# Attention on 32-row tiles, with turned scores and the exponential written into the operand of PV

**Trace summary.** The page is one execution under the profiler, slowest core; times in us unless marked ns, Lnnn a source line. Parts: engine busy times, 40 slices in busy tenths (PEclk is TensorE's granted clock), DMA queues, the critical chain, the costliest instruction groups (busy, mean ns, idle before and its releaser), DMA issues.

```text
span 455.3 us, 10848 instructions
## 1 busy us (share of the span) xinstructions
PE 396.3 (87%) x3238; PEld 313.2 (69%) x3238; DVE 390.4 (86%) x774; ACT 301.9 (66%) x796; POOL 226.6 (50%) x208
## 2 busy tenths in 40 slices
PE   3997888899899877754776899999999999998996
PEld 2663555555555546752554899989898989897996
DVE  3999999999999996998998689898999989887553
ACT  1585999999999996411555776757665666775321
POOL 3887989999999975762666004040412314000000
PEclk9999999999999995755779999999999999999999
DMA  8341000000000000040000001020202000000023
GB/s 237 105 143 55 1 1 1 0 0 0 0 0 0 0 1 1 0 129 0 0 0 1 1 1 30 36 65 1 65 0 63 0 0 0 0 0 1 26 71 92
DMA packets 12216, 12.85 MB, mean 28 GB/s; under 512 B 672, under 2 KB 8992, under 8 KB 12192
## 3 DMA queue, kind: packets, MB, share of 16 engines
q1 hardware_dynamic: 12192, 12.54, 9.1%
HBM read 10.44 MB, written 2.10 MB: 28 GB/s over the span
## 4 chain that ended last, share of the span: by engine, by line
PE 42%; DVE 11%; issue 2%; ACT 2%; POOL 1%; DVEq 1%; POOLq 0%; ACTq 0%
PE ps L1156 6%; PE ps L1158 6%; PE ps L1157 6%; PE ps L1220 3%; PE ps L1210 3%; PE ps L1175 3%; PE ps L1176 3%; PE ps L1178 3%; PE ps L1183 2%; PE ps L1180 2%; PE ps L1139 2%; PE ps L1128 2%; DVE onehot L903 1%; DVE h_all L810 1%; DVE gated_lo L931 1%
## 5 line engine op out<-in xcount | busy, mean ns | idle before, releaser
L662 ACT CAST gated_hi<-gated 128x320 fp32r<-128x320 f32 (+1 forms) x128 | 58.7, 459 | 41.1 <-DVE gated L947 37.5
L947 DVE TENSOR_TENSOR gated<-ps,silu 128x320 f32<-128x320 f32 (+1 forms) x128 | 62.7, 490 | 17.0 <-ACT silu L676 4.1
L1156 PE MATMUL ps<-slots_hi,w_lo 128*128 (+1 forms) x224 | 69.7, 311 | 0.7 <-ACT comb_t L650 0.7
L1158 PE MATMUL ps<-slots_hi,w_hi 128*128 (+1 forms) x224 | 69.1, 308 | 0.0
L1157 PE MATMUL ps<-slots_lo,w_hi 128*128 (+1 forms) x224 | 69.0, 308 | 0.0
L448 POOL TENSOR_TENSOR probs<-probs,rden 128x1024 f32<-128x1024 f32 x32 | 61.0, 1906 | 12.1 <-DVE rden L774 11.7
L438 POOL TENSOR_TENSOR k_diag<-k_all,late_sb 128x1024 f32<-128x1024 f32 x32 | 61.1, 1910 | 2.4 <-PE ps L1039 2.4
L1039 PE MATMUL ps<-k_diag,q_diag 128*128 128x512 f32 x128 | 60.3, 594 | 0.0
L481 POOL CAST w_hi<-w_raw 128x896 fp32r<-128x896 f32 x8 | 7.7, 957 | 104.1 <-PE ps L1183 104.1
L931 DVE TENSOR_TENSOR gated_lo<-gated,gated_hi 128x320 fp32r<-128x320 f32 x96 | 53.6, 559 | 1.1
L676 ACT ACTIVATE silu<-ps 128x320 f32<-128x320 f32 x96 | 41.8, 436 | 12.2 <-PE ps L1158 10.8
(11 more groups left out here) (107 smaller groups left out, 888.7 us busy)
## 6 DMA issues: line engine op xcount, KB each, us to landing
w_raw<-in_w SPq DMA_DIRECT2D x8, 448.0 KB, 3.4
ctx_ring<-in_ctx_t SPq DMA_DIRECT2D x8, 256.0 KB, 2.8
x_all<-in_x SPq DMA_DIRECT2D x8, 256.0 KB, 6.3
w_raw<-in_w SPq DMA_DIRECT2D x8, 256.0 KB, 3.7
out<-out_ring SPq DMA_DIRECT2D x8, 256.0 KB, 2.3
late_sb<-in_late SPq DMA_DIRECT2D x1, 278.5 KB, 5.4
early_sb<-in_early SPq DMA_DIRECT2D x1, 193.0 KB, 2.4
```

The lines of the kernel that those rows point to most:

```text
L662: s.copy(gated_hi[rows, part % 2, c, :], gated[rows, c % 2, :]).then_inc(s_ghi, 1)
L947: v.tensor_tensor(gated[rows, c % 2, :], ps[rows, bank, 0:PS], silu[rows, c % 2, :], ALU.mult).then_inc(s_gt, 1)
L1156: mm(to, w13_lo[:, u, cols], hi, start=True, stop=False)
L1158: mm(to, w13_hi[:, u, cols], hi, start=False, stop=True).then_inc(done, 1)
```

**Old kernel.**

| what | us |
|---|---|
| median of 3 runs | 460.37 (459.91 to 460.66) |
| profiled execution, span | 455.3 |
| busy, TensorE (matmul) | 396.3 |
| busy, VectorE | 390.4 |
| busy, ScalarE | 301.9 |
| busy, GpSimd | 226.6 |

**Reference program.**

```python
q = (layernorm(x) @ Wq.T + bq), k = (ctx @ Wk.T + bk), v = (ctx @ Wv.T + bv)   # split in 16 heads
attn = softmax(q @ k.T / sqrt(8))             # per sequence and head, 64 x 64
x = x + (attn @ v) @ Wo.T + bo
h = layernorm(x)
p = softmax(h @ gate.T)                       # the best 2 of 8 experts
x = x + sum_e p_e * (silu(h @ w1[e]) * (h @ w3[e])) @ w2[e]   # tokens within each expert's capacity
```

**Change tried.** The projections move into the attention's loop, one block of 512 tokens every four steps. A step now holds four sequences and half of their heads. Q and K are kept with their channels in rows, so that each group of 32 rows holds four heads; Q is masked into two halves and K by two more, and a product over 32 rows gives the scores of four head pairs. The scores are made twice: with the queries in rows, of which VectorE takes the maxima only, and one step later turned (keys in rows), with the maxima subtracted in the same accumulation by a product of a constant with the turned maxima. ScalarE's exponential reads these from PSUM and writes the operand of PV. V carries two columns of ones, so PV gives the sums as well; VectorE divides by them, and TensorE turns the result for the product with a rearranged Wo. Loops are unrolled. GpSimd now applies the first norm and makes masked K; VectorE copies the turned x. The statistics of the second norm are finished inside the loop. The small constants are loaded in three parts instead of two.

Core of the diff (removed functions are those of the kernel above; the names of the new ones are kept):

```diff
-GROUPS = 2
-GH = HEADS // GROUPS
-PAIRS = GH // 2
+GROUPS = 4
+GROUP = P // GROUPS
+QUAD = 4
+QUADS = SEQS // QUAD
+STEPS = 2 * QUADS
+VCOLS = 2 * HEAD + 2
...
+        mi=((p[:, None] % 32) // 16 == two[None, :]).astype(np.float32),
+        mj=((p[:, None] % 16) // 8 == two[None, :]).astype(np.float32),
+        aug=-(row == pair.reshape(1, -1)).astype(np.float32),
...
         @block.gpsimd
+            def mask_k(m):
+                u = m % 2
+                pool.wait_ge(s_k, m + 1)
+                used(pool, s_ts, 4 * (m - 1))
+                g.tensor_tensor(kx[:, u, :, :, :],
+                                k_plain[:, :].rearrange("p (b k) -> p b k", b=8).unsqueeze(2)
+                                .to_broadcast([P, 8, 2, SEQ]),
+                                cv["mj"].unsqueeze(1).unsqueeze(3).to_broadcast([P, 8, 2, SEQ]),
+                                ALU.mult).then_inc(s_kx, 1)
...
+            ln1(0)
+            clear()
+            mask_k(0)
+            ln1(1)
+            for m in range(MACROS):
+                if m + 1 < MACROS:
+                    mask_k(m + 1)
+                residual(m)
+                if m + 2 < MACROS:
+                    ln1(m + 2)
+                if m >= 2:
+                    ln2_rstd(m - 2)
+            ln2_rstd(MACROS - 2)
...
         @block.scalar
+            def q_copy(m):
+                u = m % 2
+                act.wait_ge(s_qp, m + 1)
+                used(act, s_ts, 4 * (m - 1))
+                for i in range(2):
+                    ins = s.activation(qx[:, u, :, i, :], ps[:, 7, :].rearrange("p (b q) -> p b q", b=8),
+                                       ACT.Identity, bias=cv["bqm"][:, i:i + 1], scale=cv["mi"][:, i:i + 1])
+                ins.then_inc(s_q, 1)
+            def v_copy(m):
+                u = m % 2
                 act.wait_ge(s_vp, m + 1)
+                if m == 0:
+                    act.wait_ge(s_zero, 4)
+                used(act, s_pv, 4 * (m - 1))
+                for j in range(2):
+                    rows = slice(j * SEQ, (j + 1) * SEQ)
+                    ins = s.copy(v_diag[rows, u, :, :, j * HEAD:(j + 1) * HEAD],
+                                 ps[rows, 7, :].rearrange("p (b g d) -> p b g d", b=8, d=HEAD))
+                ins.then_inc(s_v, 1)
+            def exponential(t):
+                act.wait_ge(s_ts, t + 1)
+                used(act, s_pv, t - 1)
+                s.activation(probs_t[:, t % 2, :, :], ps[:, 2:4, :], ACT.Exp, scale=HEAD ** -0.5).then_inc(s_exp, 1)
...
         @block.vector
+            def maximum(t):
+                dve.wait_ge(s_sc, t + 1)
+                if t == 0:
+                    dve.wait_ge(s_zero, 2)
+                used(dve, s_mt, t)
+                group = maxima[:, t % 2 * SEQ:(t % 2 + 1) * SEQ].rearrange("p (b c) -> p b c", b=2)
+                v.tensor_reduce(group[:, :, 0:2 * QUAD], ps[:, 0:2, :].rearrange("p b (n k) -> p b n k", k=SEQ),
+                                X, ALU.max).then_inc(s_mx, 1)
+            def maxima_copy(t):
+                rows = slice(t % 2 * SEQ, (t % 2 + 1) * SEQ)
+                dve.wait_ge(s_mt, t + 1)
+                used(dve, s_ts, t - 1)
+                v.tensor_copy(maxima_t[rows, :], ps[rows, 6, 0:P]).then_inc(s_mtc, 1)
+            def weighted(n):
+                return ps[:, 4, 0:QUAD * GROUPS * VCOLS].rearrange("p (g c) -> p g c", c=VCOLS)
+            def denominator(n):
+                dve.wait_ge(s_pv, 2 * n + 2)
+                used(dve, s_on, n)
+                v.reciprocal(rden[:, :].rearrange("p (g j) -> p g j", j=2), weighted(n)[:, :, 2 * HEAD:VCOLS]
+                             ).then_inc(s_rd, 1)
+            def normalise(n):
+                dve.wait_ge(s_rd, n + 1)
+                used(dve, s_ot, n - 1)
+                v.tensor_tensor(o_rows[:, n % 2, :].rearrange("p (g j d) -> p g j d", j=2, d=HEAD),
+                                weighted(n)[:, :, 0:2 * HEAD].rearrange("p g (j d) -> p g j d", j=2),
+                                rden[:, :].rearrange("p (g j) -> p g j", j=2).unsqueeze(3)
+                                .to_broadcast([P, QUAD * GROUPS, 2, HEAD]), ALU.mult).then_inc(s_on, 1)
...
+            for t in range(STEPS + 5):
+                m, i = t // 4, t % 4
+                if t % 2 == 1 and 0 <= (t - 3) // 2 < QUADS:
+                    denominator((t - 3) // 2)
+                    normalise((t - 3) // 2)
+                if t % 2 == 0 and 0 <= (t - 6) // 2 < QUADS:
+                    ln2_stats((t - 6) // 2)
+                if m + 2 < MACROS:
+                    ln1_stats(m + 2, i)
+                if t < STEPS:
+                    maximum(t)
+                if t % 2 == 0 and 0 <= (t - 4) // 2 < QUADS:
+                    add_residual((t - 4) // 2)
+                if m + 2 < MACROS:
+                    ln1_meanvar(m + 2, i)
+                if i == 1 and m + 1 < MACROS:
+                    turned_copy(m + 1)
+                if t < STEPS:
+                    maxima_copy(t)
...
         @block.tensor
+            def project_v(m):
+                u = m % 2
+                pe.wait_ge(s_q, m + 1)
+                for b in range(8):
+                    for j in range(2):
+                        ins = mm(ps[j * SEQ:(j + 1) * SEQ, 7, b * SEQ:(b + 1) * SEQ],
+                                 ctx_ring[:, u, b * SEQ:(b + 1) * SEQ], wv_sb[:, j * SEQ:(j + 1) * SEQ],
+                                 start=True, stop=True)
                 ins.then_inc(s_vp, 1)
...
+            def scores(t):
+                rows = [slice(r * GROUP, (r + 1) * GROUP) for r in range(GROUPS)]
+                if t < STEPS:
+                    if t == 0:
+                        pe.wait_ge(s_bo, 1)
+                    if t % 4 == 0:
+                        pe.wait_ge(s_q, t // 4 + 1)
+                        pe.wait_ge(s_kx, t // 4 + 1)
+                    used(pe, s_mx, t)
+                if t > 0:
+                    pe.wait_ge(s_mtc, t)
+                    used(pe, s_exp, t - 1)
+                for b in range(QUAD):
+                    cols = slice(b * P, (b + 1) * P)
+                    def pair(of, r):
+                        at = of // 2 % 2 * QUAD + b
+                        return [a[rows[r], of // 4 % 2, at, :, :].rearrange("p i q -> p (i q)") for a in (qx, kx)]
+                    for c in range(2):
+                        if t < STEPS:
+                            q, k = pair(t, t % 2 * 2 + c)
+                            ins = mm(ps[:, c, cols], q, k, start=True, stop=True)
+                            if b == QUAD - 1 and c == 1:
+                                ins.then_inc(s_sc, 1)
+                        if t > 0:
+                            q, k = pair(t - 1, (t - 1) % 2 * 2 + c)
+                            mm(ps[:, 2 + c, cols], k, q, start=True, stop=False)
+                    if t > 0:
+                        for c in range(2):
+                            at = rows[(t - 1) % 2 * 2 + c]
+                            ins = mm(ps[:, 2 + c, cols], cv["aug"][at, cols], maxima_t[at, :], start=False, stop=True)
+                        if b == QUAD - 1:
+                            ins.then_inc(s_ts, 1)
+            def turn_maxima(t):
+                cols = (t % 2 + 1) * SEQ
+                pe.wait_ge(s_mx, t + 1)
+                used(pe, s_mtc, t)
+                turn(ps[0:cols, 6, 0:P], maxima[:, 0:cols], ident).then_inc(s_mt, 1)
+            def weigh(t):
+                pe.wait_ge(s_exp, t + 1)
+                if t % 4 == 0:
+                    pe.wait_ge(s_v, t // 4 + 1)
+                if t % 2 == 0:
+                    used(pe, s_on, t // 2)
+                for b in range(QUAD):
+                    for c in range(2):
+                        r = t % 2 * 2 + c
+                        at = (b * GROUPS + r) * VCOLS
+                        for i in range(2):
+                            ins = mm(ps[i * SEQ:(i + 1) * SEQ, 4, at:at + VCOLS],
+                                     probs_t[:, t % 2, c, b * P + i * SEQ:b * P + (i + 1) * SEQ],
+                                     v_diag[:, t // 4 % 2, t // 2 % 2 * QUAD + b, 2 * r + i, :], start=True, stop=True)
+                ins.then_inc(s_pv, 1)
+            def turn_o(n):
+                pe.wait_ge(s_on, n + 1)
+                used(pe, s_x1, n)
+                for h in range(2):
+                    ins = turn(ps[:, 5, h * P:(h + 1) * P], o_rows[:, n % 2, h * P:(h + 1) * P], ident)
+                ins.then_inc(s_ot, 1)
+            def out_product(n):
                 pe.wait_ge(s_otc, n + 1)
+                for h in range(2):
+                    for i in range(2):
+                        for b in range(2):
+                            rows = slice(b * SEQ, (b + 1) * SEQ)
+                            ins = mm(ps[rows, 5, (2 + h) * P:(3 + h) * P],
+                                     ot_ring[rows, n % 2, h * P + i * SEQ:h * P + (i + 1) * SEQ],
```

(167 more changed lines are left out.)

240 lines of the change are left out of this document (71 added, 169 removed).

**Effect.** Change in run time: +4.0%.

| | before | after |
|---|---|---|
| median, us | 460.51 | 479.44 (478.29 to 480.56) |
| ratio, 95% interval | | 1.0403 (1.0376 to 1.0429) |
| span of the profiled execution, us | 455.3 | 476.4 |
| first row maximum starts, us | 36.96 | 19.88 |
| last row maximum starts, us | 164.96 | 179.02 |

The change is slower by 4%, 18.9 us. In the traces 18.7 us are there when the second norm ends: 17.1 us are won at the start, 31.1 us lost between the first and the last maximum, 4.6 us lost from there to the end of the norm. What follows is the same work; it took 260.1 us before and 262.5 after, and 259.6 to 263.5 in all traces of this document, so the spans (21.1 us apart) differ by more than the medians. In every run here the time is 1.8 or 1.9 us longer than its span; the traced execution of the kernel before, with a span 5 us under the median, was a short one.

What follows compares the result with a forecast made beforehand. A circle of products, maximum, turn and PV was to set the step at 4.7 us; the last maximum starts at 163 against 164.96 us. Sum: 460.4 - 2 - 7 = 451 us, 8 in 10 within 430 to 484; faster 0.55.

Steps and rivals of the forecast that it cites:

- The earlier start: Start of the attention: projections no longer lead, so the first row maximum starts near 17 us instead of 36.96 us.
- The products of a step: Scores in each loop step: 24 fp32 products on 32 rows, busiest row group eight, take 2.0 us if groups overlap.
- The counter-case named in the prediction: Score products: weight loads don't overlap between row groups; products 3.3 us, step 6.0, kernel 491 us; slower overall given 0.40.
- The step: Attention loop: products 2.0, maximum with projections 1.5, turn 0.25, PV 0.9, about 4.7 us, 0.5 us longer than before.
- a circle through VectorE's maximum: Attention loop: products, maximum, turn of the maxima, PV, next products follow one another and set the step, about 4.7 us.
- The clock: TensorE's clock level in the attention: the prediction has no term for it and gives it no size.
- The tail: Second norm behind the last maximum: statistics kept up inside the loop take 7 us off.
- the intended gain: Attention loop: VectorE, ScalarE and GpSimd are relieved and TensorE loaded; VectorE falls to about 3 us a step.

**Why the prediction was wrong.**

The prediction was 451 us, within 430 to 484 us, and faster; measured were 479.44 us, 4% slower. The range held the time, the side was wrong. The main cause of the outcome is TensorE's clock: for parts of the attention it ran at 1.2 instead of 2.4 GHz. With full-array products that nothing reads placed where the projections are missing (at the start and at the end of the loop) the changed kernel took 463.33 us, so the clock is worth about 16 of the 18.9 us (the two were timed on two chips, where the kernel before took 460.51 and 460.09 us). With such products at the start alone, two of four executions took 458.33 and 461.31 us, even with the kernel before (the other two 470.54 and 470.67). In the shortest the clock stayed up to the end of the loop, which took 148.9 us, against 150.5 with products added at both ends; so these products are themselves part of the remaining 3 us.

Even at the higher level throughout there would have been no gain clear of the scatter. Of the 28 us between 451 and 479.44 the clock is 16; a tail that won nothing where 7 us were taken off is 7.5; a loop of 150.5 instead of 145.7 us is 4.8; a start at 17.5 instead of 17 us is 0.5. These sum to 29; the rest is within the scatter of the part behind the norm.

**The earlier start: right.** With the projections moved into the loop the first maximum was put at 17 us; it came at 19.88 us, and at 17.50 us with TensorE's clock up.

**The products of a step: right.** 24 products on 32 rows were put at 2.0 us, on the reasoning that the four groups of rows overlap and the busiest has eight. They take 2.0 us. With the eight products that subtract the maxima left out, and four in the busiest group, they take 1.1 us. The Trainium skill says the same in TensorEngine Tiling (Array Packing), Key Properties, that different tiles can load weights and multiply in parallel; the trace agrees, as 24 products one after the other would take 5.6 us at the 0.235 us that 128 columns took in the old scores. The counter-case named in the prediction, that weight loads do not overlap and the products take 3.3 us (a figure for which it gives no working), did not happen.

**The step: right in size, wrong in what sets it.** 4.7 us were forecast, 4.92 measured in the steady loop. The forecast saw a circle through VectorE's maximum with a stretch of 1.5 us. In fact the output product and the projections fill that stretch, up to 2.1 us in a step with a K projection, and the products with V take 1.04 instead of 0.9 us. TensorE is busy 94.5 of 96 us in the loop. When VectorE's maximum was cut from 1.23 to 0.69 us, four steps went from 19.67 to 19.43 us only.

**The clock: missing from the sum.** This is the step that failed most. The forecast priced every product at the higher level, without a reason given. The first three intervals took 18.4 us instead of 14.8, the last two 13.5 instead of 9.8, and the drain behind them ran at the lower level too. The old kernel began with the projections of whole blocks, one behind the other, and its products run at the higher level from 16 us on; the new one spreads them over the steps, and its products ran at the lower level until 35.3 us, and until 43.4 and 51.1 us in two other traces with the same start. With six of eight blocks' projections left out, and less work, the kernel took 524.16 us, with a granted clock of 0.50 through most of the loop and TensorE busy for 23.7 of 24 us. The Trainium skill (TensorE: Matmul & The Clock Gate, What's actually happening) puts it as "the default state is throttled, and activity releases the throttle". The traces agree in that full-array products put into the pauses were followed by the higher level at 7.5 to 10.0 us; but busy records were not enough, as a TensorE busy for nearly all of a stretch stayed at 0.50.

**The tail: wrong sign.** This is the other step that failed. Seven us were taken off for the second norm since its statistics are kept up in the loop; it became 4.6 us longer (34.9 us from the start of the last maximum to the end of the last normalisation, 30.3 before). The last products ran at half clock, and the norm's first pass on VectorE now waits for the end of the loop (195.2 us, where the old kernel began at 171.4 and worked it into the drain). It still runs beside GpSimd's splitting of the weights: the first 12 passes take 7.85 us, where four passes behind the splitting take 1.10. With the clock held to the loop's end by filling, this tail takes 30.8 us, about as long as before. So even then there was nothing to win.

**Where the intended gain went.** Three engines were relieved, but TensorE was not far from full before: 86.3 of 96 us in the loop, 3.75 us of a step of 4.17. Now it is busy 4.84 us of 4.92. Some 0.9 us of that are the projections (K 0.96, the turns of x about 0.5, Q 0.97, V 1.08 us, every four steps); the rest, about 4.0 us, is no less than the old attention had. So the loop gained nothing from the relief and took the projections on top, 22.5 us in all with the clock held, against 19.5 us of earlier start. The products that subtract the maxima are a large part of it: without them, with the same filling, the kernel took 436.09 us in one run, 25.6 us less than the kernel before on that chip. That kernel computes the softmax without a shift, which holds only while no exponential overflows; what the old attention would gain from leaving its own shift out was not measured.

**What to carry to other kernels.**

Where all engines are full, add up TensorE's time per step for both versions before counting what the others save; work moved into a loop that TensorE fills costs its whole time. When a change thins out a kernel's full-array products or takes them out of a stretch, don't price that stretch at the higher level unseen: here busy stretches without them ran at half the granted clock. Putting such products back where nothing reads them tests this. Read the level from the duration of one and the same product at several places, not from the busy share.

**What the hardware showed.**

- TensorE was busy for 23.7 of 24 us, by products on 32 rows and small ones, at a granted clock of 0.50 for most of 180 us; the forecast had priced a busy engine at the higher level.
- The moment at which the clock rises or falls moves between executions of the same loop: up at 35.3, 43.4 and 51.1 us in three traces without filling at the start, at 7.5 to 10.0 us in four with it; down at 168.4, 175.5 and 179.9 us in three of the whole loop without filling at the end, 10 to 25 us after the last projection.
- A trace's record of the clock begins with the first rise. Ahead of it the column read 1.00 while a projection took 2.08 us, nearly twice what it took later (1.12 us).
- Products in different groups of 32 rows overlap: 24 products of 128 fp32 columns in 2.0 us with eight in the busiest group, 16 in 1.1 us with four.
